# A two-layer Perceiver block: where the second batch's keys and values are projected, and where the key rows are loaded from

## The chip, the cores and the metric

One core of a Trainium2 chip runs one hand-scheduled program. Each engine (TensorE, VectorE, ScalarE, GpSimd, and SyncE, which issues DMAs) has its own instruction list, and semaphores join them. The metric is the device time of one execution in microseconds, as a median over runs.

## What is computed

The reference takes `x` of shape [2, 128, 128] through six residual steps, each behind a LayerNorm: cross-attention to a context, causal self-attention with latent keys, one selected dense layer; then cross-attention, causal self-attention and a routed mixture of experts. The change touches only the two cross-attentions. Cut to what matters:

```python
# ctx: [2, 2048, 128]; 16 heads of 8; two layers, each with its own wk and wv
q = einsum('bfd,dnh->bfnh', layernorm(x), wq) * 8 ** -0.5
k = einsum('btd,dnh->btnh', ctx, wk)
v = einsum('btd,dnh->btnh', ctx, wv)
weights = softmax(einsum('btnh,bfnh->bnft', k, q) + bias, axis=-1)
attn = einsum('bnft,btnh->bfnh', weights, v)
x = x + einsum('bfnh,nhd->bfd', attn, wo)
```

Neither k nor v depends on x, so both can be made at any time before they are used. Keys and queries are each split into three bf16 parts (high, middle, low), so that bf16 matmuls give nearly fp32 scores.

## The kernel before, in words

**Units.** A cross-attention layer (`cross(l)` of each engine) is 16 units: eight pairs of heads of batch 0 (n = 0 to 7), then eight of batch 1 (n = 8 to 15). For a unit, TensorE computes scores twice. Phase A (`a_head`, queries stationary, 512 keys at a time) feeds VectorE's maxima; `put_exp` adds the negated maximum to the query rows; phase B (`b_unit`, keys stationary) gives transposed scores that ScalarE exponentiates (`exp_unit`); `pv_group` multiplies them by the values. Phase A runs ahead: in unit n, quarters k = 0, 1 do the second half of A of unit n+1, and k = 2, 3 the first half of unit n+2. Before unit 0 stands a ramp of six A steps.

**Keys.** `WK` times 512 context rows gives a [128, 512] block in PSUM, a row per head and dimension. For batch 0 (`prep_k`, four blocks) ScalarE, VectorE and GpSimd split it into `kparts`, [128 rows, 3 parts, 4096 keys], bf16. For batch 1 (`ramp_k`) the four blocks are projected between the A steps of the ramp, copied by ScalarE into `s_sb` (`stage_k`), and split by GpSimd alone (`split_k`, four instructions each, one block in each of units 0 to 3). `store_k` writes the parts to a DRAM tensor, `kscr`, and `load_head` fetches for each unit the rows of its two heads into one of four buffers `kpair`: three DMAs a head, with the eight rows of a part repeated 3, 2 and 1 times.

```python
row = a * HOFF + K_BASE[kp]
src = kscr[l, b, kp, p * 2 + a:p * 2 + a + 1, :, :].rearrange("h d t -> (h d) t")
src = src.unsqueeze(1).to_broadcast([HD, times, SK])
eng.dma_start(kpair[u][row:row + times * HD, :], src).then_inc(S(f"k_loaded{u}"), 16)
```

SyncE issues them in the order of the units; the load of unit n waits until phase B of unit n-4 has freed the buffer. For the first unit of layer 0 ScalarE issues the second head's three.

**Values.** `prep_v` projects four tiles of 128 context rows into a PSUM bank (four matmuls; ScalarE copies 512 columns into `v_all`): four calls for batch 0, in the prologue for layer 0 and around self-attention for layer 1. Batch 1's sixteen tiles are `side_v`: two tiles in quarter k = 0 of each of units 0 to 7, a ScalarE copy of 256 columns, and a wait at k = 3.

**Prologue, layer 0.** TensorE: warm-up, `prep_k`, LayerNorm transposes, `query`, four `prep_v`, `place_q` (query rows into four banks), a flag that chooses between a program with mask and one without, `cross(0)`. ScalarE: the copies for these, a sum over the second mask (`flag_f`), its DMAs, two `put_rows`, two logarithm and exponential steps on `gum`, four `stage_k`. VectorE: two `put_rows`, maxima.

**Between the layers.** `norm("n1")`, self-attention, `prep_v(1, 2)` and `(1, 3)`, `norm("n2")`, the dense layer (`ff_out`), `norm("n3")`, `query(1)`, `place_q`, and the ramp of layer 1.

Most of TensorE's instructions are recorded under the helper line L899 (`mm`), and ScalarE's copies under L409.

Of the kernel before, what the change touches and what calls it, by code (L numbers as in the profile page):

```python
# [16 lines left out]
P = 128  # L17
B = 2
H = 16
# [17 lines left out]
RAMP_BANK = (4, 5, 7, 4)  # L37
# [32 lines left out]
def perceiver_kernel(nc, packA, packB, packC, packR, packM, ffnW, ffnb, mask, ctxT, selq_d, rep_d, out):  # L70
    with ExitStack() as ctx:
# [11 lines left out]
        kscr = nc.dram_tensor("k_scratch", (2, B, PARTS, H, HD, SK), BF16, kind="Internal").ap()  # L83

# [125 lines left out]
        def v_bank(l, c):  # L210
            return 7 - c % 2 if l else 2 + c % 2

        def load_head(eng, l, p, b, u, a):

            for kp in range(PARTS):
                times = K_TIMES[kp]
                row = a * HOFF + K_BASE[kp]
                src = kscr[l, b, kp, p * 2 + a:p * 2 + a + 1, :, :].rearrange("h d t -> (h d) t")
                src = src.unsqueeze(1).to_broadcast([HD, times, SK])
                eng.dma_start(kpair[u][row:row + times * HD, :], src).then_inc(S(f"k_loaded{u}"), 16)  # L220

# [4 lines left out]
        def _(sp):  # L226
# [11 lines left out]
            def store_k(l, b, half):  # L238

                sp.wait_ge(S("k_low"), 8 * l + 4 * b + 2 * half + 2)  # L240
                t = half * SK // 2
                for kp in range(PARTS):
                    sp.dma_start(kscr[l, b, kp, :, :, t:t + SK // 2],
                                 kparts[:, kp, b * SK + t:b * SK + t + SK // 2]).then_inc(S(f"k_stored{b}"), 16)

            def load_k(l, p, b, u):
                for a in range(2):
                    load_head(sp, l, p, b, u, a)

            def cross_k(l, n):  # L250
                if n % NP == 0:
                    sp.wait_ge(S(f"k_stored{n // NP}"), 16 * 2 * PARTS * (l + 1))
                if l or n >= U:
                    sp.wait_ge(S("b_done"), 8 * (NN * l + n - U + 1))
                load_k(l, n % NP, n // NP, n % U)
# [5 lines left out]
            load_head(sp, 0, 0, 0, 0, 0)  # L261
            for n in range(1, 3):
                cross_k(0, n)
            sp.dma_start(wB[:, :], packB).then_inc(S("in_B"), 16)
            for n in range(3, 6):
                cross_k(0, n)
            for half in range(2):
                store_k(0, 1, half)
                cross_k(0, 6 + half)
# [12 lines left out]
            for half in range(2):  # L282
                store_k(1, 0, half)
            for n in range(6):
                cross_k(1, n)
            for half in range(2):
                store_k(1, 1, half)
                cross_k(1, 6 + half)
            for n in range(8, NN):
                cross_k(1, n)  # L290
# [6 lines left out]
        def _(pool):  # L297
# [18 lines left out]
            def split_k(l, i):  # L316
# [5 lines left out]
                if l and i == 0:  # L322
                    pool.wait_ge(S("k_stored1"), 16 * 2 * PARTS)
# [10 lines left out]
            def cross(l):  # L334
                g0 = NN * l
                for n in range(NN):
                    g = g0 + n
                    m3 = m_rows[n % 2][:, :].rearrange("q (a r) -> q a r", a=2)
                    pool.wait_ge(S("neg_done"), g + 1)
                    if g >= 2:  # L340
                        pool.wait_ge(S("qe_rows"), g - 1)
                    pool.tensor_copy(m3[:, :, HR], negm[n % 2][:, :]).then_inc(S("m_high"), 1)  # L342
                    pool.wait_ge(S("m_high"), g + 1)
                    pool.tensor_tensor(m3[:, :, HR + 1], negm[n % 2][:, :], m3[:, :, HR], ALU.subtract) \
                        .then_inc(S("m_rows"), 1)
                    if n < 4:
                        split_k(l, n)
# [51 lines left out]
        def _(act):  # L399
# [11 lines left out]
            def prep_k(l, c):  # L411
                act.wait_ge(S("k_proj"), 4 * l + c + 1)
                if l and c == 0:
                    act.wait_ge(S("k_stored0"), 16 * 2 * PARTS)
                copy(kparts[:, 0, c * 512:(c + 1) * 512], bank[:, k_bank(l, c), :]).then_inc(S("k_high"), 1)

            def stage_k(l, i):

                act.wait_ge(S("k_ramp"), 4 * l + i + 1)
                copy(s_sb[:, i, :], bank[:, RAMP_BANK[i], :]).then_inc(S("k_staged"), 1)  # L420

            def prep_v(l, c):
                act.wait_ge(S("v_proj"), 4 * l + c + 1)
                copy(v_all[l][:, 0, c * 4:c * 4 + 4, :, 0:HD],
                     bank[:, v_bank(l, c), :].rearrange("p (k h d) -> p k h d", k=4, h=H)).then_inc(S("v_copied"), 1)

            def side_v(l, i):

                act.wait_ge(S("v_side"), 8 * l + i + 1)
                copy(v_all[l][:, 1, 2 * i:2 * i + 2, :, 0:HD],  # L430
                     bank[:, 6, 256:512].rearrange("p (k h d) -> p k h d", k=2, h=H)).then_inc(S("v_sided"), 1)
# [8 lines left out]

            def cross(l):
                g0 = NN * l

                def put_rows(k):
                    act.wait_ge(S("q_placed"), l + 1)
                    copy(q_rows[:, 2 * k:2 * k + 2, :], bank[:, Q_BANK[k], :].rearrange("p (i q) -> p i q", i=2)) \
                        .then_inc(S("q_rows"), 1)
# [16 lines left out]
                for k in range(2):  # L464
                    put_rows(k)
                if l == 0:
# [4 lines left out]
                for i in range(4):  # L471
                    stage_k(l, i)
                put_qe(0)
                for n in range(NN):
                    for j in range(8):
# [3 lines left out]
                        if j == 3 and n < NP:  # L479
                            side_v(l, n)  # L480
# [58 lines left out]
            for c in range(4):  # L539
                prep_v(0, c)  # L540

            act.wait_ge(S("in_mask1"), 16)
            act.activation(s_sb[:, 0:4, :].rearrange("p w n -> p (w n)"), mask_s[:, 1, :], ACT.Abs,
                           accum_out=flag_f[:, 1:2]).then_inc(S("mask1_sum"), 1)
            act.wait_ge(S("k_stored0"), 16 * 2 * PARTS)
            act.wait_ge(S("k_ones"), U)
            load_head(act, 0, 0, 0, 0, 1)
# [5 lines left out]
            for c in range(2, 4):  # L553
                prep_v(1, c)
            norm("n2")
            norm("n3")
# [27 lines left out]
        def _(dve):  # L584
# [76 lines left out]

            def cross(l):
                g0 = NN * l

                def put_rows(k):
                    dve.wait_ge(S("q_placed"), l + 1)
                    V.tensor_copy(q_rows[:, 2 * k:2 * k + 2, :],
                                  bank[:, Q_BANK[k], :].rearrange("p (i q) -> p i q", i=2)).then_inc(S("q_rows2"), 1)
# [24 lines left out]
                for k in range(2, 4):  # L693
                    put_rows(k)
# [98 lines left out]
            for c in range(4):  # L793
# [4 lines left out]
                            ALU.add, accum_out=flag_f[:, 0:1])  # L798
            dve.wait_ge(S("mask1_sum"), 1)
# [95 lines left out]
        def _(pe):  # L895
# [10 lines left out]
            def ramp_k(l, i):  # L906
# [3 lines left out]
                if i == 3:  # L910
                    pe.wait_ge(S("k_staged"), 4 * l + 1)
                mm(bank[:, RAMP_BANK[i], :], WK[l], ctxT_s[:, (4 + i) * 512:(5 + i) * 512]).then_inc(S("k_ramp"), 1)
# [4 lines left out]
            def prep_v(l, c):  # L917
                if c >= 2:
                    pe.wait_ge(S("v_copied"), 4 * l + c - 1)
                for i in range(4):  # L920
                    last = v_tile(bank[:, v_bank(l, c), i * P:(i + 1) * P], l, 4 * c + i)
                last.then_inc(S("v_proj"), 1)

            def side_v(l, i):

                for t in range(2):
                    last = v_tile(bank[:, 6, 256 + t * P:256 + (t + 1) * P], l, KB + 2 * i + t)
                last.then_inc(S("v_side"), 1)
# [25 lines left out]
            def cross(l, masked):  # L954
# [26 lines left out]
                def b_unit(n, j):  # L981
# [5 lines left out]
                    if n == 0 and j == 0:  # L987
                        pe.wait_ge(S("k_staged"), 4 * (l + 1))
# [10 lines left out]
                def pv_group(n, k):  # L999
# [3 lines left out]
                    if n == NP and k == 0:  # L1003
                        pe.wait_ge(S("v_sided"), 8 * (l + 1))
# [8 lines left out]
                def heads(n):  # L1013

                    pe.wait_ge(S("o_taken"), g0 + n + 1)
# [6 lines left out]
                for i, (n, w) in enumerate([(0, 0), (0, 1), (0, 2), (0, 3), (1, 0), (1, 1)]):  # L1022
# [3 lines left out]
                    if 1 <= i < 5:  # L1026
                        ramp_k(l, i - 1)
                put_exp(0)
                if l == 0:
                    pe.wait_ge(S("in_B"), 16)  # L1030
                for n in range(NN):
                    for k in range(4):
                        an, aw = (n + 1, 2 + k) if k < 2 else (n + 2, k - 2)
                        if k == 3 and n < NP:
                            pe.wait_ge(S("v_sided"), 8 * l + n + 1)
# [8 lines left out]
                        if k == 0 and n < NP:  # L1044
                            side_v(l, n)
# [37 lines left out]
            def self_attention(l):  # L1083
# [10 lines left out]
                if l == 0:  # L1094
                    pe.wait_ge(S("v_copied"), 6)
# [71 lines left out]
            for c in range(4):  # L1167
                prep_v(0, c)
# [3 lines left out]
            place_q()  # L1172
            pe.wait_ge(S("flag_rows"), 1)
# [4 lines left out]
            pe.wait_ge(S("v_copied"), 4)  # L1178
# [16 lines left out]
            prep_v(1, 3)  # L1195
            norm("n2")
# [3 lines left out]
            last.then_inc(S("ff_out"), 1)  # L1200
            norm("n3")
            query(1)
            pe.wait_ge(S("q_split"), 2)
            pe.wait_ge(S("v_copied"), 8)
# [119 lines left out]
```

## Time and profile before

| | us |
|---|---|
| median of 3 runs (340.57 to 342.66) | 340.97 |
| the profiled execution | 341.83 |
| its span, first to last instruction | 340.0 |
| TensorE busy in the span | 290.2 |
| VectorE busy | 241.4 |
| ScalarE busy | 219.4 |
| GpSimd busy | 85.8 |

The mean granted TensorE clock was 0.915 of full speed. All times in the rows count from the start of the span. The table is an average over unlike stages: a prologue to about 26 us, layer 0's cross-attention to 130.5, the small stages to 179.5, layer 1's cross-attention to 280.1, and the tail.

### The profile page before, as it was taken

How to read it: one execution, taken by the hardware profiler on the slowest of the kernel's cores; microseconds unless marked ns; L12 is line 12 of the kernel's file. 1: busy time of each engine (PE TensorE's matmuls, PEld its weight loads, DVE VectorE, ACT ScalarE, POOL GpSimd, SP SyncE). 2: the span in 40 equal slices, each digit the busy share in tenths (PEclk: the TensorE clock that was granted, in tenths of full speed). 3: DMA queues.
4: the chain of work that ended last, by engine and by line, in shares of the span. 5: the costliest groups of instructions: out<-in, count | busy, mean ns of one | idle time of the engine just before them, and what ended most of it. 6: DMA issues, size and time to landing. Idle time of an engine off the chain costs nothing.

```text
span 340.0 us, 9877 instructions
## 1 busy us (share of the span) xinstructions
PE 290.2 (85%) x4098; PEld 189.0 (56%) x4098; DVE 241.4 (71%) x393; ACT 219.4 (65%) x447; POOL 85.8 (25%) x155
## 2 busy tenths in 40 slices
PE   7809899999999997889548899999999984956796
PEld 6602576766666644735412576766766652433655
DVE  4926878788999925566547878888999904694572
ACT  4553788888898872176212788888898880473141
POOL 5500855000000023083000755000000000570033
PEclk9956999999999998797856999999999996999599
DMA  7944226421224504320000026321222000000000
GB/s 255 402 160 152 61 69 239 125 73 61 85 72 117 193 2 185 97 89 2 0 2 0 3 71 209 119 75 59 84 68 76 3 4 0 1 1 2 0 0 17
DMA packets 10544, 27.49 MB, mean 81 GB/s; under 512 B 2193, under 2 KB 3153, under 8 KB 10114
## 3 DMA queue, kind: packets, MB, share of 16 engines
q1 hardware_dynamic: 10424, 26.64, 23.3%
q8 instruction: 34, 0.56, 0.7%
q10 hardware_dynamic: 74, 0.20, 0.2%
q14 instruction: 12, 0.10, 0.1%
HBM read 20.41 MB, written 6.42 MB: 79 GB/s over the span
## 4 chain that ended last, share of the span: by engine, by line
PE 71%; DVE 11%; issue 5%; ACT 4%; SPq 3%; POOL 3%; DMA 3%; DVEq 0%; POOLq 0%
PE bank L899 67%; SPq L220 3%; PE bank L1113 2%; DMA wB<-in_packB 1%; DVE s_mx L744 1%; DMA k_scratch<-kparts 1%; DVE s_sb L750 1%; DVE kparts L643 1%; POOL y L307 1%; ACT probs L461 1%; PE bank L933 1%; DVE k_rest L640 1%; DVE mx L672 1%; POOL s_sb L353 1%; DVE mask_s L755 1%
## 5 line engine op out<-in xcount | busy, mean ns | idle before, releaser
L672 DVE TENSOR_REDUCE mx<-bank 128x2 f32<-128x1024 f32 x128 | 154.5, 1224 | 29.4 <-PE bank L899 27.3
L461 ACT ACTIVATE probs<-bank 128x512 f32<-128x512 f32 x256 | 139.6, 596 | 13.7 <-PE bank L899 8.3
L899 PE MATMUL bank<-q_exp,kpair 64*128 64x128 bf16 x1024 | 84.2, 217 | 1.0 <-DMA wB<-in_packB 0.4
L899 PE MATMUL bank<-kpair,q_rows 64*128 64x512 bf16 x256 | 74.3, 392 | 8.4 <-DMA kpair<-k_scratch 6.9
L899 PE MATMUL bank<-probs,v_all 128*9 128x128 f32 x2048 | 79.9, 274 | 1.1 <-ACT probs L461 1.0
L899 PEld LDWEIGHTS bank<-q_exp,kpair 64*128 64x128 bf16 x1024 | 55.2, 94 | 30.7 <-issue 17.6
L899 PEld LDWEIGHTS bank<-probs,v_all 128*9 128x9 f32 x2048 | 43.1, 90 | 15.5 <-ACT probs L461 4.0
L342 POOL CAST m_rows<-negm 128x2 bf16<-128x2 f32 x32 | 6.1, 192 | 160.4 <-DVE negm L679 160.4
L899 PEld LDWEIGHTS bank<-kpair,q_rows 64*128 64x128 bf16 x256 | 22.7, 94 | 17.6 <-issue 13.0
L409 ACT ACTIVATE s_sb<-bank 128x512 f32<-128x512 f32 x24 | 14.3, 594 | 21.1 <-PE bank L899 21.1
L409 ACT ACTIVATE v_all<-bank 128x256 f32<-128x256 f32 (+1 forms) x26 | 11.9, 456 | 9.6 <-PE bank L899 9.6
L353 POOL TENSOR_SCALAR_AFFINE_SELECT s_sb<-s_sb 128x512 f32<-128x512 f32 x16 | 12.7, 806 | 16.1 <-ACT s_sb L409 16.1
L1113 PE MATMUL bank<-wA,s_sb 128*128 128x128 f32 x64 | 11.2, 302 | 5.6 <-DVE mask_s L755 4.9
L899 PE MATMUL bank<-v_all 128*128 128x512 f32 x32 | 14.9, 597 | 0.7 <-DVE v_all L738 0.6
L409 ACT ACTIVATE o_sb<-bank 128x128 f32<-128x128 f32 x32 | 8.9, 278 | 9.7 <-PE bank L899 9.7
L744 DVE TENSOR_REDUCE s_mx<-s_sb 128x4 f32<-128x512 f32 x16 | 10.6, 684 | 6.1 <-POOL s_sb L353 5.9
L1113 PEld LDWEIGHTS bank<-wA,s_sb 128*128 128x128 f32 x64 | 7.4, 150 | 12.3 <-ACT s_sb L501 10.9
L501 ACT ACTIVATE s_sb<-s_sb 128x512 f32<-128x512 f32 x16 | 10.1, 630 | 6.4 <-POOL s_sb L365 4.7
L307 POOL TENSOR_TENSOR y<-ve,mhalf 128x2 f32<-128x2 f32 x6 | 4.2, 696 | 39.6 <-DVE ve L622 39.6
L933 PE MATMUL bank<-wA,xn 128*128 128x128 f32 x12 | 3.6, 385 | 11.9 <-DVE xn L631 11.9
L409 ACT ACTIVATE xnT<-bank 128x256 f32<-128x256 f32 x6 | 2.3, 384 | 17.5 <-PE bank L933 17.5
L899 PE MATMUL bank<-wB,o_sb 128*128 128x18 f32 x64 | 12.7, 274 | 0.9 <-ACT o_sb L409 0.8
(193 smaller groups left out, 373.7 us busy)
## 6 DMA issues: line engine op xcount, KB each, us to landing
k_scratch<-kparts SPq DMA_DIRECT2D x24, 256.0 KB, 2.7
kpair<-k_scratch SPq DMA_DIRECT2D x63, 96.0 KB
kpair<-k_scratch SPq DMA_DIRECT2D x63, 64.0 KB
ctxT_s<-in_ctxT SPq DMA_DIRECT2D x4, 512.0 KB, 5.9
mask_s<-in_mask SPq DMA_DIRECT2D x2, 1024.0 KB, 10.7
kpair<-k_scratch SPq DMA_DIRECT2D x63, 32.0 KB
wM<-in_packM SPq DMA_DIRECT2D x1, 1728.0 KB, 6.9
wB<-in_packB SPq DMA_DIRECT2D x1, 662.0 KB, 4.8
```

The lines of the kernel that those rows point to most:

```text
L220: eng.dma_start(kpair[u][row:row + times * HD, :], src).then_inc(S(f"k_loaded{u}"), 16)
L307: pool.tensor_tensor(y0[:, :], ve[:, :], mhalf[:, :], ALU.pow).then_inc(S(f"{ph}_y0"), 1)
L342: pool.tensor_copy(m3[:, :, HR], negm[n % 2][:, :]).then_inc(S("m_high"), 1)
L353: pool.affine_select(out=v, in_=v, compare_op=ALU.is_ge, fill=(-BIG if l == 0 else -10000.0), base=0, pattern=[[0, 4], [-1, P]], channel_m ...
L409: return act.activation(dst, src, ACT.Copy, scale=scale)
L461: act.activation(probs[:, j % 4, :], bank[:, 4 + j % 2, :], ACT.Exp).then_inc(S("exp_done"), 1)
L501: act.activation(s_sb[:, w, :], s_sb[:, w, :], ACT.Exp).then_inc(S("s_exp"), 1)
L672: V.tensor_reduce(mx[n % 2][:, w, :], bank[:, 2 * (w % 2):2 * (w % 2) + 2, :], AX.X, ALU.max) \
L744: V.tensor_reduce(s_mx[:, w, :], s_sb[:, w, :].rearrange("p (h k) -> p h k", h=4), AX.X, ALU.max) \
L899: return T.matmul(out_, lhsT=lhsT, rhs=rhs, start=start, stop=stop, **kw)
L933: last = T.transpose(bank[:, 0, b * P:(b + 1) * P], xn[:, b, :], ident)
L1113: last = T.transpose(bank[:, w % 2, h * P:(h + 1) * P], s_sb[:, w, h * P:(h + 1) * P], ident)
```

## The change

- The scratch tensor in DRAM goes, with `store_k`, `load_head` and all waits on `k_stored`. `load_k` reads the same rows from `kparts` in SBUF. SyncE issues all six DMAs of every unit.
- Layer 0's batch 1 keys are projected in the prologue (`early_k`, in the place of the four `prep_v`), and staged there; layer 1's, two blocks after `prep_v(1, 3)` and two after the dense layer.
- GpSimd splits three of the four blocks (layer 0), or two (layer 1), before its first unit, the rest behind the first unit or two.
- `side_v` goes. Eight `prep_v` of four tiles make all values: layer 0 has three before the ramp, four in it and one behind `put_exp(0)`; layer 1 has four before the ramp and four in it.
- In layer 0, `put_rows` stands ahead of the branch, on ScalarE behind the mask sum and ahead of the first three value copies. `packB` is loaded behind unit 1's keys, not unit 2's, and TensorE waits for it at `heads(0)`.

```diff
-            for half in range(2):
-                store_k(0, 0, half)
-            sp.wait_ge(S("k_stored0"), 16 * 2 * PARTS)
+            def load_k(p, b, u):
+                for a in range(2):
+                    h = (2 * p + a) * HD
+                    for kp in range(PARTS):
+                        times = K_TIMES[kp]
+                        row = a * HOFF + K_BASE[kp]
+                        src = kparts[h:h + HD, kp, b * SK:(b + 1) * SK].unsqueeze(1).to_broadcast([HD, times, SK])
+                        sp.dma_start(kpair[u][row:row + times * HD, :], src).then_inc(S(f"k_loaded{u}"), 16)
...
             def cross_k(l, n):
                 if n % NP == 0:
-                    sp.wait_ge(S(f"k_stored{n // NP}"), 16 * 2 * PARTS * (l + 1))
+                    sp.wait_ge(S("k_low"), 8 * l + 4 * (n // NP) + 4)
...
             def cross(l):
                 g0 = NN * l
+                for i in range(4 - K_LATE[l]):
+                    split_k(l, i)
...
-                    if n < 4:
-                        split_k(l, n)
+                    if n < K_LATE[l]:
+                        split_k(l, 4 - K_LATE[l] + n)
...
-                for i in range(4):
-                    stage_k(l, i)
+                for c in range(V_EARLY[l], 8 - (l == 0)):
+                    prep_v(l, c)
                 put_qe(0)
+                if l == 0:
+                    prep_v(0, 7)
...
-            for c in range(4):
-                prep_v(0, c)
...
-            act.wait_ge(S("k_stored0"), 16 * 2 * PARTS)
-            act.wait_ge(S("k_ones"), U)
-            load_head(act, 0, 0, 0, 0, 1)
+            for k in range(2):
+                put_rows(0, k)
+            for c in range(V_EARLY[0]):
+                prep_v(0, c)
...
+            def early_k(l, i):
+                if l == 0:
+                    pe.wait_ge(S(f"in_ctx{2 + i // 2}"), 16)
+                    if i >= 2:
+                        pe.wait_ge(S("k_rest1"), i + 1)
+                elif i >= 2:
+                    pe.wait_ge(S("k_staged"), 4 + i - 1)
+                mm(bank[:, EARLY_BANK[l][i], :], WK[l], ctxT_s[:, (4 + i) * 512:(5 + i) * 512]).then_inc(S("k_ramp"), 1)
...
-                    if n == 0 and j == 0:
-                        pe.wait_ge(S("k_staged"), 4 * (l + 1))
+                    if n == 0 and j < 2:
+                        pe.wait_ge(S("v_copied"), 8 * (l + 1) - (l == 0 and j == 0))
...
                     if 1 <= i < 5:
-                        ramp_k(l, i - 1)
+                        prep_v(l, V_EARLY[l] + i - 1)
                 put_exp(0)
                 if l == 0:
-                    pe.wait_ge(S("in_B"), 16)
+                    prep_v(0, 7)
...
-                        if k == 0 and n < NP:
-                            side_v(l, n)
...
             prep_v(1, 2)
             pe.wait_ge(S("att"), 2)
             prep_v(1, 3)
+            for i in range(2):
+                early_k(1, i)
             norm("n2")
...
             last.then_inc(S("ff_out"), 1)
+            for i in range(2, 4):
+                early_k(1, i)
             norm("n3")
```

## Rows read from the trace of the kernel before

**Rows 1.** The page: busy time of the engines, and the slices.

```profile
PE 290.2 (85%) x4098; PEld 189.0 (56%) x4098; DVE 241.4 (71%) x393; ACT 219.4 (65%) x447; POOL 85.8 (25%) x155
...
PEclk9956999999999998797856999999999996999599
```

**Rows 2.** The chain that ended last, prologue: start, length, what.

```profile
14.06 1.16 POOL kparts L313
...
16.87 3.78 DMA k_scratch<-kparts
```

**Rows 3.** The timeline of the prologue and ramp: start us, us, engine, what.

```profile
10.81 3.79 PE L899 MATMUL bank<-wA,ctxT_s 128*128 128x128 f32 x32
...
16.82 1.91 ACT L543 ACTIVATE s_sb<-mask_s 128x2048 f32<-128x2048 f32 x1 [1.58 <-DMA mask_s<-in_mask]
...
22.71 1.09 ACT L409 ACTIVATE q_rows<-bank 128x512 bf16<-128x512 f32 x2 [3.89 <-issue]
...
26.18 1.04 PE L899 MATMUL bank<-kpair,q_rows 64*128 64x512 bf16 x4 [6.87 <-DMA kpair<-k_scratch]
...
35.92 0.21 PE L899 MATMUL bank<-q_exp,kpair 64*128 64x128 bf16 x1 [0.41 <-DMA wB<-in_packB]
```

**Rows 4.** The timeline of GpSimd in layer 0: parts of a split, then one row a unit.

```profile
35.10 0.61 POOL L324 CAST kparts<-s_sb 128x512 bf16<-128x512 f32 x1
...
37.70 1.16 POOL L331 TENSOR_TENSOR kparts<-k_rest,kparts 128x512 bf16<-128x512 f32 x1
...
75.31 0.19 POOL L342 CAST m_rows<-negm 128x2 bf16<-128x2 f32 x1 [5.53 <-DVE negm L679]
...
81.32 0.19 POOL L342 CAST m_rows<-negm 128x2 bf16<-128x2 f32 x1 [5.54 <-DVE negm L679]
...
108.02 0.19 POOL L342 CAST m_rows<-negm 128x2 bf16<-128x2 f32 x1 [4.86 <-DVE negm L679]
...
113.35 0.19 POOL L342 CAST m_rows<-negm 128x2 bf16<-128x2 f32 x1 [4.86 <-DVE negm L679]
```

**Rows 5.** Groups of copies by form, 36 to 82 us, and prologue: busy, mean ns.

```profile
L409 ACT ACTIVATE v_all<-bank 128x256 f32<-128x256 f32 x8 | 3.2, 394 | 0.0
...
L409 ACT ACTIVATE v_all<-bank 128x512 f32<-128x512 f32 x4 | 2.4, 600 | 1.4 <-PE bank L899 1.4
```

**Rows 6.** SyncE's queue: one unit's six loads.

```profile
52.97 3.84 SPq L220 DMA_DIRECT2D kpair<-k_scratch  x6
```

**Rows 7.** Windows: PE, PEld, DVE, ACT, POOL busy, clock, DMA share, GB/s.

```profile
129.00:130.00 1.00, 0.19 (x8) 0.20 (x12) 0.69 (x1) 0.76 (x2) 0.73 (x1) 1.00 1.00 373
72.00:75.90 3.90, 3.81 (x76) 2.75 (x76) 3.14 (x4) 3.26 (x8) 0.40 (x2) 1.00 0.33 104
```

**Rows 8.** Windows as above, the ramp of layer 0 and the stages before layer 1.

```profile
26.15:31.00 4.85, 4.82 (x10) 1.26 (x10) 3.55 (x3) 1.27 (x3) 0.00 (x0) 0.50 0.35 108
31.10:35.90 4.80, 3.78 (x13) 1.01 (x13) 3.74 (x4) 2.07 (x4) 1.05 (x4) 1.00 0.63 211
...
170.00:172.00 2.00, 0.00 (x0) 0.00 (x0) 1.02 (x8) 0.00 (x0) 0.69 (x1) 0.50 0.00 0
...
181.00:183.00 2.00, 2.00 (x4) 0.10 (x2) 1.52 (x2) 0.41 (x1) 0.00 (x0) 0.50 0.00 0
```

**Rows 9.** The timeline of the stages before layer 1.

```profile
162.72 2.00 PE L899 MATMUL bank<-wB,ctxT_s 128*128 128x128 f32 x16
...
166.77 0.58 PE L933 MATMUL bank<-wA,xn 128*128 128x128 f32 x2 [2.05 <-DVE xn L631]
...
172.39 0.73 PE L933 MATMUL bank<-wA,xn 128*128 128x128 f32 x2 [3.33 <-DVE xn L631]
...
175.73 0.29 DVE L649 CAST q_parts<-q_rest 128x256 bf16<-128x256 f32 x1
```

**Rows 10.** The timeline: the same cast in the prologue, beside GpSimd.

```profile
14.35 1.01 DVE L649 CAST q_parts<-q_rest 128x256 bf16<-128x256 f32 x1
```

**Rows 11.** The timeline of TensorE, phase A of unit 15 in each layer.

```profile
112.72 0.39 PE L899 MATMUL bank<-kpair,q_rows 64*128 64x512 bf16 x1
...
266.09 0.39 PE L899 MATMUL bank<-kpair,q_rows 64*128 64x512 bf16 x1
```

More of the change, by code:

```diff
@@ L281, in _ @@
             sp.dma_start(bsel[:, :], ffnb[bass.ds(idx, 1), :].to_broadcast([P, P])).then_inc(S("in_sel"), 16)
[L282 to L289, printed above, removed]
+            for n in range(NN):
                 cross_k(1, n)
@@ L463, in cross @@
                 k1_after = {(14, 7): 0, (15, 2): 1, (15, 4): 2, (15, 6): 3}
-                for k in range(2):
-                    put_rows(k)
-                if l == 0:
+                if l:
+                    for k in range(2):
+                        put_rows(l, k)
+                else:
                     act.wait_ge(S("gum_sum"), 1)
@@ L554, in _ @@
                 prep_v(1, c)
+            for i in range(2):
+                stage_k(1, i)
             norm("n2")
+            for i in range(2, 4):
+                stage_k(1, i)
             norm("n3")
@@ L691, in divide @@
                             .then_inc(S("o_div"), 1)
-                for k in range(2, 4):
-                    put_rows(k)
+                if l:
+                    for k in range(2, 4):
+                        put_rows(l, k)
                 for w in range(4):
@@ L798, in _ @@
                             ALU.add, accum_out=flag_f[:, 0:1])
+            for k in range(2, 4):
+                put_rows(0, k)
             dve.wait_ge(S("mask1_sum"), 1)
@@ L917, in prep_v @@
             def prep_v(l, c):
-                if c >= 2:
-                    pe.wait_ge(S("v_copied"), 4 * l + c - 1)
+                used = [i for i in range(c) if V_BANK[l][i] == V_BANK[l][c]]
+                if used:
+                    pe.wait_ge(S("v_copied"), 8 * l + used[-1] + 1)
                 for i in range(4):
-                    last = v_tile(bank[:, v_bank(l, c), i * P:(i + 1) * P], l, 4 * c + i)
+                    last = v_tile(bank[:, V_BANK[l][c], i * P:(i + 1) * P], l, 4 * c + i)
                 last.then_inc(S("v_proj"), 1)
[L924 to L928, printed above, removed]
             def transpose_xn(ph):
@@ L1166, in _ @@
             query(0)
-            for c in range(4):
-                prep_v(0, c)
+            for i in range(4):
+                early_k(0, i)
             pe.wait_ge(S("q_split"), 1)
@@ L1172, in _ @@
             place_q()
+            for c in range(V_EARLY[0]):
+                pe.wait_ge(S("k_staged"), c + 1)
+                prep_v(0, c)
+            pe.wait_ge(S("k_staged"), 4)
             pe.wait_ge(S("flag_rows"), 1)
@@ L1195, in _ @@
             prep_v(1, 3)
+            for i in range(2):
+                early_k(1, i)
             norm("n2")
@@ L1200, in _ @@
             last.then_inc(S("ff_out"), 1)
+            for i in range(2, 4):
+                early_k(1, i)
             norm("n3")
```

93 lines of the change are left out of this document (31 added, 62 removed).

## The prediction

> **What bounds the kernel now.** I read the page first, for which engine is nearly full and where it is not; then the chain of work that ended last, for the places where something other than TensorE ends a wait; then the timeline of those places; then windows, for the DMA rate and the clock. The page says TensorE, busy 290.2 of 340.0 us, with slices at a lower clock near the start and around 170 us [rows 1]. Inside the cross-attentions TensorE has no gap, so an instruction taken out of a unit comes off the time. In the prologue it is not TensorE. The chain runs through the last split of a key block (it ends at 15.22), and the store to DRAM (landing at 20.65) [rows 2]; then the loads, until phase A starts at 26.18 after 6.87 us of idleness ended by a load [rows 3].
>
> **Values out of the units.** In the units that carry `side_v`, GpSimd's once-a-unit row comes every 6.01 us (75.31 to 81.32), in later ones every 5.33 (108.02 to 113.35) [rows 4]. The difference is 0.68 us. Seven such intervals stand in a layer, and unit 0 carries one more, which I count at 0.5 because that unit has a late start to hide some of it: 7 x 0.68 + 0.5 = 5.3 a layer, 10.6 in two. Could the first eight units stay at 6.01 for another reason? GpSimd's splits stand in units 0 to 3 only, and units 5 to 7 have the same 6.01 without them, so no. I take 10.6, bounds 9 and 11.
>
> The same values now cost TensorE four `prep_v` a layer in the ramp, in the places of four key blocks. A `prep_v` is eight matmul records, 3.79 / 4 = 0.95 us [rows 3]; `ramp_k` ran about 1.1 at the full clock, so I put the exchange at nothing (bounds -0.5 and +0.5 a layer). ScalarE's copy is 600 ns for 512 columns against the same for a key block; the sixteen 394 ns copies of `side_v` go [rows 5].
>
> **The start of layer 0.** Without store and with the wait on `k_low` at 15.22, SyncE issues unit 0's six loads in 3.84 us [rows 6], done by 19.1. The nearest rows for landing are the DRAM loads, about 2 us from issue: 21. The mask transfers still fill the DMA engines to about 16.7 (ScalarE's wait for the second mask ends at 16.82 [rows 3]), which delays only the first of the six. What is late next is ScalarE, through which all must go now: mask sum and its read-out to 18.83, two `put_rows` in 1.1 (1.09 before), three value copies at 0.60, 21.8. TensorE waits for the third copy ahead of the branch. So phase A starts at 21.8, not 26.18: -4.4. Bounds: -5 and -2 (a load that takes 2 us more). The seven pieces that ScalarE has here were under the DMA wait before; that cover is gone, and each 0.1 us more on it is 0.1 us more on the whole.
>
> Given back: `prep_v(0, 7)` stands between `put_exp(0)` and the first phase B. There TensorE idled 0.41 us for the copy into `q_exp` [rows 3]; with 0.95 us of matmuls it starts 0.5 later, and the second B step waits for ScalarE to copy the last values, 0.3 to 0.4 more: +0.9. `packB` is not waited for there any longer; its wait ended no later than the `q_exp` copy, so that is worth 0. A split takes GpSimd 3.76 us (35.10 to 38.86) [rows 4], so the three run from 15.2 to 26.6; `m_rows` of unit 0 isn't wanted before about 29, so they hide. Queued behind GpSimd's waits is only that, and SyncE's wait for `k_low` of batch 1 comes at unit 8, long after.
>
> The clock: the ramp ran at 0.50, the 1.2 GHz level, until 31, and at 1.00 after [rows 8]; TensorE had idled 6.87 us before it. The new gap is some 2 us, behind three `prep_v`. The 4.85 us at the low level hold ten matmul records, the 4.80 after it thirteen; ten at the high level would take some 3.3 with their waits (an estimate), 1.5 less. I count half, -0.8 (bounds 0 and -1.9). Sum of the start: -4.4 + 0.9 - 0.8 = -4.3.
>
> **Between the layers.** `early_k(1, 0)` and `(1, 1)` take about 0.9 us each at the full clock behind `prep_v(1, 3)`, which ends at 164.7 [rows 9]: 166.5, before the transposes at 166.77. The other two fit between the dense layer's matmuls (to about 169) and the transposes at 172.39 [rows 9], where TensorE does nothing for 3.3 us. If the clock is low there, two blocks take twice the time, some 4 us, and norm n3 comes 0.8 later (its ScalarE copy is queued behind two `stage_k`). For the other sign: the clock was 0.50 from 170 to beyond 183 [rows 8], after that idle stretch, through query, `place_q` and half the ramp; filled, it may stay at 1.00, worth about 0.5 + 0.6 + 1.4 = 2.5. Then GpSimd's two splits now run from 171.4 to 179, beside VectorE's norm and query chain. A cast there took 0.29 us [rows 9]; the same cast in the prologue, with GpSimd working, 1.01 [rows 10]: +0.7, twice that at most. I take half the clock's gain and one such collision: -1.25 + 0.7 = -0.6 (bounds -2.5 and +2.2).
>
> **The loads during the units.** The costliest unknown. Nothing in this trace reads few partitions of SBUF with many DMA engines. A unit's loads move 384 KiB (393 KB): 48 rows of 4 KB for each head. From DRAM they kept pace with SyncE's issuing, 104 GB/s over 3.9 us [rows 7], in a period of 5.33. They may take up to 5.3 us before TensorE notices. From SBUF all bytes of a head come out of eight neighbouring partitions. Below: the DRAM read goes, some tenths of latency, hidden, so 0. Above: four neighbouring partitions give only one engine's rate; the price is the first rival's. I take the lower end: the same loads already write into eight neighbouring rows (the third part, 32 KB) within the 0.6 us between issues, with no lag behind it; that is a write, and short, so my chance for it is no better than two in three.
>
> **Sum.** -10.6 - 4.3 - 0.6 = -15.5. Against the profiled execution: span 340.0 - 15.5 = 324.5, and 341.83 - 15.5 = 326.3; the median of the runs was 0.9 lower: 325.5. I say 326. With the bounds of the terms this case runs from 320 to 332.
>
> **Rivals.** *One: the loads out of eight partitions become the bound (slower).* In the store at 129 us sixteen engines moved 373 GB/s, 23.3 each [rows 7], say 24. If each group of four neighbouring partitions gives one engine's rate, a head's eight give 48 GB/s and a unit's 393 KB take 8.2 us. In layer 0 the loads start behind the masks at 16.7, and unit 15's keys land at 16.7 + 16 x 8.2 + 1 = 149; phase A of unit 15 stood at 112.7 [rows 11]: +36. In layer 1 four units are loaded ahead; unit 4's loads can go at 193, and unit 15's land at 193 + 12 x 8.2 + 2 = 293, against 266.1 [rows 11]: +27. Together 341 + 63 = 404. It decides from 5.33 us a unit (74 GB/s); at 5.9 the gain is gone, and at 6.5 the sums give 122 and 273, +9 and +7: 357. For it: all six loads of a unit go through the same two neighbourhoods one after the other. Against it: what is said above of the writes.
>
> The Trainium skill ("SBUF — State Buffer", section "Door 1: The DMA port swizzle") states just this rule: DMA bandwidth depends on how many of 16 ports the partitions reach, four neighbouring ones (with those 32 further on) share a port, and a port gives about 27 GB/s. By that figure, an estimate, a unit would take 7.2 us and the kernel about 376 us. No row here shows a read that would test it.
>
> *Two: about the same.* The loads take near 5.9 us a unit, or the gain at the units is real and a stall the size of 10 us stands at the start (unit 1's keys, or V behind ScalarE's two steps on `gum`, which now stand ahead of the ramp's value copies): 338 to 344.
>
> *Three: the start is not worth it.* ScalarE's chain and the collisions take back what the store gave: only the 10.6 stay, 330. It is in the first case's range, and counts to it.
>
> **How the numbers follow.** Forecast, with rival three: 0.62. Two: 0.08. One: 0.30, of which 0.12 for partial contention (345 to 362) and 0.18 for the full price. The range reaches from 319 to 361: it holds nearly all of the forecast, rival two and the partial part, and leaves out the full one and small tails, 2 in 10. Both signs hold much, so the forecast's own range stands beside it: 320 to 332. A measurement can tell about 1% here; faster by more 0.63, within 0.07, slower 0.30.
>
> **What would show it.** Right: GpSimd's row every 5.33 us from unit 1 on in both layers; phase A from about 22 us; no TensorE wait ended by `kpair<-kparts` in the units; the granted clock at 1.00 from before 30 us and through 175 to 183. Rival one shows as a period of 7 us or more in all units from the third on, TensorE waits for `kpair`, a DMA share that stays up through the unit and a rate near 50 GB/s. What makes the prediction wrong otherwise: VectorE or ScalarE as the limit once `side_v` is gone from the first eight units, or a norm n3 pushed back by staging copies.

## The result, and the profile after

| | before | after |
|---|---|---|
| median of 10 runs each, same chip, us | 342.57 (340.57 to 345.27) | 368.23 (367.32 to 372.94) |
| the profiled execution | 341.83 | 370.67 |
| its span | 340.0 | 368.7 |

The changed kernel is slower: ratio 1.0738, 95% interval 1.0700 to 1.0776. The forecast was 326 us, faster. The page after (busy time, and the slices), which answers to [rows 1]:

```profile
PE 299.3 (81%) x4098; PEld 194.1 (53%) x4098; DVE 244.5 (66%) x393; ACT 220.4 (60%) x439; POOL 86.1 (23%) x155
...
PEclk9967999989999998596975899999999999699689
DMA  7845444544444710443000034444444400000000
GB/s 252 293 62 126 56 66 62 83 63 62 60 65 63 206 46 9 57 61 47 0 2 0 0 44 61 65 62 57 65 63 66 55 2 2 0 1 2 0 0 16
```

TensorE has 9 us more of busy time in a span 29 us longer, so most of the loss is waiting. The third line says what on: the DMA share stands at 4 or 5 tenths through nearly all of both cross-attentions, and the rate beside it mostly at 56 to 66 GB/s. The list of TensorE's waits (what it waited for: us in total, times, longest) names it:

```profile
PE bank L874 <- DMA kpair<-kparts: 20.9, 21, 2.4
PE bank L905 <- DVE xn L602: 10.8, 5, 3.4
PE bank L874 <- issue: 9.4, 1, 9.4
```

The timeline of GpSimd's once-a-unit row after, against [rows 4]:

```profile
46.91 0.19 POOL L315 CAST m_rows<-negm 128x2 bf16<-128x2 f32 x1 [4.86 <-DVE negm L651]
...
52.25 0.19 POOL L315 CAST m_rows<-negm 128x2 bf16<-128x2 f32 x1 [4.86 <-DVE negm L651]
...
64.37 0.19 POOL L315 CAST m_rows<-negm 128x2 bf16<-128x2 f32 x1 [6.11 <-DVE negm L651]
...
70.86 0.19 POOL L315 CAST m_rows<-negm 128x2 bf16<-128x2 f32 x1 [6.02 <-DVE negm L651]
...
77.39 0.19 POOL L315 CAST m_rows<-negm 128x2 bf16<-128x2 f32 x1 [6.05 <-DVE negm L651]
...
86.70 0.19 POOL L315 CAST m_rows<-negm 128x2 bf16<-128x2 f32 x1 [8.84 <-DVE negm L651]
```

The first interval, 5.34 us, is the forecast one: as long as loads are ahead, `side_v` is gone and its 0.68 us are gained. Then the period goes to 6.5 us. Each such unit begins with a TensorE wait for its keys:

```profile
64.96 0.39 PE L874 MATMUL bank<-kpair,q_rows 64*128 64x512 bf16 x2 [0.85 <-DMA kpair<-kparts]
...
71.49 0.39 PE L874 MATMUL bank<-kpair,q_rows 64*128 64x512 bf16 x2 [0.88 <-DMA kpair<-kparts]
...
79.58 0.39 PE L874 MATMUL bank<-kpair,q_rows 64*128 64x512 bf16 x2 [2.44 <-DMA kpair<-kparts]
```

SyncE's own queue shows why: 48 loads, eight units, take 52.02 us to issue, 6.50 a unit, where a unit's six took 3.84 before [rows 6]. SyncE hardly pauses in that stretch: one issue takes 1.14 us in the median, against 0.66 before.

```profile
70.59 52.02 SPq L235 DMA_DIRECT2D kpair<-kparts  x48
```

To put the loss in its stages I took four marks from the timeline of TensorE: the first phase A of layer 0, the last `wB,o_sb` matmul of its cross-attention, and the same two of layer 1. What lies behind the last mark is 59.6 us in both kernels. The stretches between marks, in us, for all kernels of this study (the experiments are told below), each from one profiled execution:

| kernel | first phase A | layer 0 | between | layer 1 |
|---|---|---|---|---|
| before | 26.2 | 104.7 | 48.7 | 100.9 |
| after | 28.6 | 115.4 | 54.1 | 111.0 |
| after, loads from DRAM | 29.0 | 100.6 | 52.2 | 96.4 |
| before, loads from SBUF | 29.7 | 126.9 | 48.4 | 114.6 |
| after, key rows 2 apart | 27.2 | 101.0 | 52.9 | 97.2 |
| after, key rows 4 apart | 25.3 | 100.8 | 51.3 | 96.5 |
| after, heads in turn | 28.2 | 101.5 | 52.1 | 96.4 |
| heads in turn, late splits | 27.7 | 100.9 | 47.5 | 96.5 |
| 4 apart, late splits | 27.6 | 100.2 | 47.1 | 95.1 |
| 4 apart, late splits in both layers | 26.7 | 100.4 | 47.5 | 95.1 |
| after, no branch | 24.1 | 119.1 | 52.2 | 110.1 |
| 4 apart, no branch | 23.2 | 100.8 | 52.3 | 96.4 |

After against before: +2.4 at the start, +10.7 in layer 0, +5.4 between, +10.1 in layer 1, together the 28.7 us between the two spans but for rounding. How far one execution can be from another shows in two rows: "4 apart" and "4 apart, late splits" are the same program up to layer 1, and their first phase A stands at 25.3 and 27.6.

### The profile page after: what moved, and what is told of

The parts are those of the page before. It is cut to its first block, busy times and chain, and to the rows that moved or that the text cites. A ratio compares the mean times of both kernels' runs of the same rounds, so it can differ in the third digit from the quotient of the medians.

```text
span 368.7 us, 9846 instructions
## 1 busy us (share of the span) xinstructions
PE 299.3 (81%) x4098; PEld 194.1 (53%) x4098; DVE 244.5 (66%) x393; ACT 220.4 (60%) x439; POOL 86.1 (23%) x155
## 4 chain that ended last, share of the span: by engine, by line
PE 44%; SPq 16%; DMA 15%; DVE 11%; issue 6%; ACT 4%; POOL 3%; DVEq 0%; POOLq 0%
PE bank L874 41%; SPq L235 15%; DMA kpair<-kparts 14%; DMA ctxT_s<-in_ctxT 2%; PE bank L1081 2%; DVE s_mx L717 1%; DVE s_sb L723 1%; ACT probs L427 1%; POOL y L280 1%; DVE xn L602 1%; PE bank L905 1%; DVE mx L644 1%; DVE mask_s L728 1%; POOL s_sb L326 1%; POOL s_sb L338 0%
## 5 line engine op out<-in xcount | busy, mean ns | idle before, releaser
L644 DVE TENSOR_REDUCE mx<-bank 128x2 f32<-128x1024 f32 x128 | 154.4, 1224 | 53.7 <-PE bank L874 51.3
L427 ACT ACTIVATE probs<-bank 128x512 f32<-128x512 f32 x256 | 142.0, 596 | 41.1 <-PE bank L874 37.2
L874 PE MATMUL bank<-kpair,q_rows 64*128 64x512 bf16 x256 | 70.7, 398 | 31.9 <-DMA kpair<-kparts 20.9
L874 PE MATMUL bank<-q_exp,kpair 64*128 64x128 bf16 x1024 | 89.7, 219 | 1.3 <-ACT probs L427 0.5
L874 PE MATMUL bank<-probs,v_all 128*9 128x128 f32 x2048 | 81.7, 278 | 1.1 <-ACT probs L427 1.0
L874 PEld LDWEIGHTS bank<-q_exp,kpair 64*128 64x128 bf16 x1024 | 58.0, 95 | 35.3 <-issue 14.9
L874 PEld LDWEIGHTS bank<-kpair,q_rows 64*128 64x128 bf16 x256 | 20.8, 94 | 37.2 <-DMA kpair<-kparts 24.5
L382 ACT ACTIVATE v_all<-bank 128x512 f32<-128x512 f32 (+1 forms) x18 | 10.1, 576 | 26.9 <-PE bank L874 26.9
L1081 PE MATMUL bank<-wA,s_sb 128*128 128x128 f32 x64 | 12.1, 320 | 5.8 <-DVE mask_s L728 5.1
L468 ACT ACTIVATE s_sb<-s_sb 128x512 f32<-128x512 f32 x16 | 10.1, 629 | 6.6 <-POOL s_sb L338 4.7
L382 ACT ACTIVATE q_exp<-bank 128x128 bf16<-128x128 f32 x32 | 8.9, 279 | 6.2 <-PE bank L874 6.1
L874 PE MATMUL bank<-xnT,wM 128*128 128x256 f32 x36 | 12.0, 484 | 0.8 <-DVE v_all L861 0.8
```

The source lines that it names most:

```text
L382: return act.activation(dst, src, ACT.Copy, scale=scale)
L427: act.activation(probs[:, j % 4, :], bank[:, 4 + j % 2, :], ACT.Exp).then_inc(S("exp_done"), 1)
L468: act.activation(s_sb[:, w, :], s_sb[:, w, :], ACT.Exp).then_inc(S("s_exp"), 1)
L644: V.tensor_reduce(mx[n % 2][:, w, :], bank[:, 2 * (w % 2):2 * (w % 2) + 2, :], AX.X, ALU.max) \
L874: return T.matmul(out_, lhsT=lhsT, rhs=rhs, start=start, stop=stop, **kw)
L1081: last = T.transpose(bank[:, w % 2, h * P:(h + 1) * P], s_sb[:, w, h * P:(h + 1) * P], ident)
```

## The experiments

**1. Where the eight rows of a head stand.** If the loads are slow because a head's eight rows are neighbours, then putting the rows apart must end it with everything else kept. The columns of the key weights are reordered, so that the projection itself puts a head's rows two or four partitions apart; the loads take them with a step. The bytes, the packets and the order of issue stay.

```diff
-                    h = (2 * p + a) * HD
+                    h = 2 * p + a
+                    first = 32 * (h // 4) + h % 4
...
-                        src = kparts[h:h + HD, kp, b * SK:(b + 1) * SK].unsqueeze(1).to_broadcast([HD, times, SK])
+                        src = kparts[first:first + 29:4, kp, b * SK:(b + 1) * SK].unsqueeze(1).to_broadcast([HD, times, SK])
...
+    order = [(4 * (r // 32) + r % 4) * HD + r % 32 // 4 for r in range(P)]
```

The second one has `first = 16 * (h // 2) + h % 2` and a step of 2.

> The changed kernel with the columns of the key weights in another order, so that a head's eight key rows stand four partitions apart (0, 4, ..., 28) in place of next to each other; bytes, DMAs and all else as in the changed kernel. Theory N (neighbours: eight DMA engines reading two groups of four neighbouring partitions share the rate of two): a unit's loads drop from 6.5 us to the 3.9 us of their issue, units run at 5.33 us, the kernel at 330 to 338 us. Theory S (any read of repeated rows out of SBUF is slow): 368 us, units still 6.5 us.

> As before, but the eight rows stand two partitions apart (0, 2, ..., 14): four groups of four neighbours are touched in place of two. Theory N: half the sharing, so a unit's loads take at least 6.5 / 2 = 3.3 us of reading, below their issue time: the same time as rows_step4 within 1%, with DMA packets that take about half as long as in the changed kernel (DMA share per byte between the two). Theory S: 368 us.

Measured: four apart 336.44 us, ratio 0.9811 (0.9767 to 0.9854); two apart 338.33 us, ratio 0.9864 (0.9816 to 0.9912). A change in which partitions a row stands on, and in nothing else, takes some 30 us off. Theory N holds in both. The 393 KB of a unit are the same in all. Windows of equal units of layer 0 (PE, PEld, DVE, ACT, POOL busy, clock, DMA share, GB/s); after:

```profile
93.00:102.00 9.00, 8.13 (x164) 5.46 (x161) 6.97 (x7) 6.78 (x14) 0.39 (x2) 1.00 0.48 61
```

two apart:

```profile
93.00:102.00 9.00, 8.99 (x186) 6.13 (x186) 8.38 (x9) 7.99 (x17) 0.79 (x4) 1.00 0.34 75
```

four apart:

```profile
93.00:102.00 9.00, 9.00 (x186) 6.39 (x188) 8.42 (x9) 8.31 (x19) 0.40 (x2) 1.00 0.20 74
```

Rate over share and over 16 engines is what one engine moves while it has a packet: 61 / (0.48 x 16) = 7.9 GB/s after, 75 / (0.34 x 16) = 13.8 two apart, 74 / (0.20 x 16) = 23.1 four apart. A head's rows lie in two, four and eight groups of four partitions in the three kernels, and the rate goes up with the groups. The last agrees with the 23.3 of [rows 7]. The packets say the same: one of 4 KB took 0.622 us in the median after, 0.319 two apart, 0.161 four apart, and 0.159 from DRAM in the kernel before (72 to 106 us of each trace). That is near 4 : 2 : 1, as if the rows that share a group of four took turns.

**2. The same source in the kernel before.** Only the source of the loads is changed; stores to DRAM, `side_v` and the waits stay.

```diff
-                src = kscr[l, b, kp, p * 2 + a:p * 2 + a + 1, :, :].rearrange("h d t -> (h d) t")
-                src = src.unsqueeze(1).to_broadcast([HD, times, SK])
+                h = (2 * p + a) * HD
+                src = kparts[h:h + HD, kp, b * SK:(b + 1) * SK].unsqueeze(1).to_broadcast([HD, times, SK])
```

> The kernel before with one line changed: its loads read the eight neighbouring rows of kparts in SBUF; the stores to DRAM, now unread, and all waits stay. If the loads alone explain the loss: units of 6.5 us in both layers, about +12 us in layer 0 and +9 in layer 1, 362 to 368 us. If the new schedule (projections, splits, V in the ramps) is to blame: 343 us.

Measured: 382.22 us, ratio 1.1154 (1.1101 to 1.1206). The source alone costs 39 us, more than both had put on it. The gaps between GpSimd's rows show where: some 9 to 11 us at four places (38.44 to 49.82, 73.86 to 83.98, 91.31 to 100.25, 241.69 to 253.14). In the first TensorE waits 5.9 us for `packB`, which stands behind the loads in SyncE's queue. At two others the stores of batch 1's keys share that queue with the loads; that these stores are the cause of the surplus is argued from their place, not shown.

**3. The changed schedule with the DRAM tensor kept.** The other half of the change: all of its new order, but stores and loads through DRAM.

> The changed kernel's schedule with the loads as before: key parts are stored to DRAM and read from there. If the loads alone explain the loss: the forecast 10.6 us of the values minus 3 us of collisions before layer 1, and the old start: 332 to 336 us. If the schedule is to blame: 355 to 368 us.

Measured: 339.76 us, ratio 0.9909 (0.9878 to 0.9939). Without the SBUF source the change gains 1%. The units run as forecast (100.6 and 96.4); the range given was missed because phase A began at 29.0 and the stretch between layers was 52.2. These two became experiments 4 and 5.

**4. The start.** In the changed kernel phase A of unit 0 begins at 28.60, behind 9.42 us of idle time that no recorded event ends. The timelines of TensorE and ScalarE:

```profile
28.60 1.04 PE L874 MATMUL bank<-kpair,q_rows 64*128 64x512 bf16 x4 [9.42 <-issue]
```

```profile
18.38 1.07 ACT L382 ACTIVATE q_rows<-bank 128x512 bf16<-128x512 f32 x2
19.34 1.57 ACT L382 ACTIVATE v_all<-bank 128x512 f32<-128x512 f32 x3
20.93 1.28 ACT L435 ACT_TABLE_LOAD   x1
```

ScalarE is done with everything TensorE waits for at 20.9, and the keys have landed at 23.23, as the chain shows; 5.4 us are left.

```profile
19.04 4.19 DMA kpair<-kparts
23.23 5.37 issue
```

In the record of the queue that fetches instructions a packet of 16 KB lies at 26.02 in this kernel, and at 22.70 with the rows four apart, whose phase A is at 25.28. In all seven kernels with the branch whose phase A no recorded event releases, it begins 1.5 to 1.7 us after the end of such a packet. So the suspect is the code behind the branch between the masked and the unmasked program. The test leaves the masked program and the branch out (the mask of this data needs neither):

```diff
-            with pe.If(entries > 0):
-                cross(0, True)
-            with pe.Else():
-                cross(0, False)
+            cross(0, False)
```

> The changed kernel without the branch: TensorE goes straight into the program without mask (the one with mask is left out; the flag is still computed and waited for). Theory B (what TensorE waits for ahead of phase A is the code behind the branch, whose fetch by DMA comes late among the key loads): phase A starts when unit 0's keys have landed, at 23.3 to 24 us and not at 28.6. The units are bound by the loads, so the kernel gains less, 1 to 5 us: 363 to 367. Rival (a load or a copy is what it waits for): 28.6 us and 368.

> rows_step4 without the branch, in the same way. Theory B: phase A starts at 21 to 22 us, not at 25.3, and the kernel gains 3 to 4.5 us: 332 to 333. Rival: 25.3 us and 336.

Measured: without the branch, the changed kernel has phase A at 24.11, ended by the keys' DMA, and takes 367.6 us, ratio 1.0671 (1.0607 to 1.0735), an interval that overlaps the changed kernel's: no gain in the whole is told apart. With the rows four apart: 334.42 us, ratio 0.9678 (0.9608 to 0.9747), and no fetch near 22 us. Phase A is at 23.18 there, later than the 21 to 22 that theory B gave: ScalarE's third value copy ended only at 21.77, since the second mask came 1.1 us later than in the kernel with the branch, and 1.4 us more have no recorded event.

```profile
24.11 1.04 PE L874 MATMUL bank<-kpair,q_rows 64*128 64x512 bf16 x4 [4.17 <-DMA kpair<-kparts]
```

So the start is 4.5 us earlier without the branch in one and 2.1 in the other. The second figure is soft: the same start with the branch stood at 27.56 in another kernel, which would make it 4.4. Steadier is the time from when keys and copies are there to phase A: 5.4 and 4.4 us with the branch, 0 and 1.4 without. In the kernel before nothing of this shows, since the last wait there ended on a DMA [rows 3]; a fetch of 16 KB ended at 22.7 there, and if it is the branch's, 1.7 us later is still ahead of 26.18. Note the first of the two: of 4.5 us gained at the start only 0.8 are left at the end of layer 0 (143.19 against 144.00), because the loads set that end. That is the mark of a bound elsewhere. What of the branch costs the time, the fetch or something else in it, isn't told apart.

**5. GpSimd's splits between the layers.** With the bound gone the stretch was still 51.3 us against 48.7. The timelines after, VectorE and GpSimd:

```profile
187.72 1.01 DVE L600 SCALAR_TENSOR_TENSOR rstd<-yt,y 128x2 f32<-128x2 f32 x1
188.76 1.94 DVE L602 TENSOR_SCALAR xn<-wA,mv,rstd 128x128 f32<-128x128 f32 x2
```

```profile
187.56 1.15 POOL L297 TENSOR_TENSOR k_rest<-s_sb,kparts 128x512 f32<-128x512 f32 x1
188.78 0.61 POOL L300 CAST kparts<-k_rest 128x512 bf16<-128x512 f32 x1
```

A step on two numbers a row takes VectorE 1.01 us beside GpSimd; with the rows four apart it is the same (1.00 and 1.94). The edit, on the kernel with the rows four apart, puts all four splits of layer 1 behind its first units:

```diff
-K_LATE = (1, 2)
+K_LATE = (1, 4)
```

> rows_step4 with K_LATE[1] = 4: in layer 1 GpSimd splits no block before unit 0 and one in each of units 0 to 3, as in the kernel before. Theory G (GpSimd's splits hold up VectorE's norm n3 and query casts): the transposes of norm n3 come 1.7 us behind GpSimd's power again and not 3.3 and 4.5 us, the stretch from the end of layer 0 to phase A of layer 1 is 2.5 to 3.3 us shorter than in rows_step4, the kernel at 333 to 334 us. Rival (VectorE slow for another reason, or the splits then delay the first units): 336 us, no change.

Measured: 333.4 us, ratio 0.9687 (0.9636 to 0.9738), the lowest median of all kernels here, before and after among them. The same two steps now:

```profile
167.83 0.16 DVE L601 SCALAR_TENSOR_TENSOR rstd<-yt,y 128x2 f32<-128x2 f32 x1
168.03 0.60 DVE L603 TENSOR_SCALAR xn<-wA,mv,rstd 128x128 f32<-128x128 f32 x2
```

The stretch went from 51.3 to 47.1, 4.2 us, more than the 2.5 to 3.3 expected, and the two steps are 2.2 of it. The next run puts off layer 0's splits as well, `K_LATE = (4, 4)`.

> rows_step4 with K_LATE = (4, 4): GpSimd splits one block behind each of units 0 to 3 in both layers. Theory G: layer 1 as in step4_late_splits (333.4); in layer 0 the early splits stood beside the mask sum and the waits for code and keys, so moving them gives 0 to 0.5 us: 333. Rival (they held up query's cast and the start in layer 0 too): 331 or less.

Measured: 335.06 us, ratio 0.972 (0.9654 to 0.9787), not told apart from 0.9687; its profiled span, 329.4, is that of the other, 329.6. What the splits ahead of unit 0 of layer 0 cost, if anything, can't be measured here.

**6. The order of the loads, for a rival of the mechanism.** Experiment 1 shows that the place of the rows matters, but not whether each transfer is slow by itself whatever stands beside it, or whether what is full is the group of partitions that one head's transfers share. Here the rows stay neighbours, and the six loads of a unit are issued with the two heads in turn, part by part.

```diff
-                for a in range(2):
-                    h = (2 * p + a) * HD
-                    for kp in range(PARTS):
+                for kp in range(PARTS):
+                    for a in range(2):
+                        h = (2 * p + a) * HD
```

> The changed kernel, rows next to each other again, but the six loads of a unit issued with the two heads in turn (part by part) in place of one head after the other. If the sharing is between engines that read the same four partitions at the same moment, and each engine takes its packets in the order of issue, the engines stay in step and nothing changes: units 6.5 us, 368 us. If alternating the heads spreads the reads over twice as many partitions: up to 32 us less, 336 us.

Measured: 339.77 us, ratio 0.9896 (0.9843 to 0.9949). My theory had said no change (368), and fell; the rival's 336 was right to 4 us. Two swapped lines give back 28.5 us of the median, more than the 25.7 by which the change had made it slower. Its window, and SyncE's queue:

```profile
93.00:102.00 9.00, 8.99 (x188) 6.27 (x185) 8.48 (x9) 8.04 (x18) 0.80 (x4) 1.00 0.42 79
```

```profile
65.86 41.51 SPq L235 DMA_DIRECT2D kpair<-kparts  x48
```

TensorE is never without keys in the units (8.99 of 9.00). The second row reads as 5.19 us a unit, but it isn't what the loads need: it holds SyncE's waits between units, and is 41.48 with the rows four apart and 43.10 in the kernel before. How near the loads are to their limit shows in the share of the time in which any of their 4 KB packets is in flight (72 to 106 us): 100% after, 98% with the heads in turn, 78% two apart, 48% four apart, 65% in the kernel before. So there is enough here, and little to spare. An engine moves 79 / (0.42 x 16) = 11.8 GB/s while it has a packet, near the 13.8 of rows two apart. So in the issued order of the change three transfers in a row went through one head's eight partitions while the neighbours' eight stood idle; in turn, two transfers that follow each other use four groups of four. This explains experiments 1 and 6 together. It rests on the rates; which transfers overlapped at a moment is not shown.

**7. Both cheap edits together**, the heads in turn and `K_LATE = (1, 4)`, on the changed kernel.

> The changed kernel with the two edits that need no new layout: a unit's six loads issued with the two heads in turn, and all four of GpSimd's splits of layer 1 behind its first units (none before the first). If what holds the alternated kernel at 339.8 us is not the loads any more but the stretch between the layers, this gives back there what it gave with the spread rows (4 to 5 us of the stretch): a ratio near 0.975 to 0.98, some 335 to 336 us, SyncE's 48 loads still in about 41.5 us (5.2 a unit), and no TensorE wait for kpair in the units. Rival: alternating leaves the loads just short of their need (a DMA share of 0.44 against 0.23 with the spread rows over 64 to 86 us), so that with a shorter stretch before layer 1, or the units no longer held back by the splits, a wait for kpair comes up in layer 1 and the time stays at 339 to 341, ratio 0.99.

Measured: 335.1 us, ratio 0.9754 (0.9711 to 0.9797). The stretch between the layers is 47.5 (from 52.1), and the layers stay at 100.9 and 96.5 with no TensorE wait for `kpair` among the seven longest. Its interval overlaps that of the rows four apart with late splits, so the permutation of the weights isn't shown to be worth more than the order of issue.

## Why the prediction was wrong, step by step

**The step that failed** is "I take the lower end" for the loads. The lower end was 0, and the runs put on that source 28.5 us in the changed schedule (368.23 against 339.76 with DRAM; beside their own runs of before, ratios 1.0738 and 0.9909). The ground given for 0 was bad: the third part's writes into eight neighbouring rows are 32 KB and stand alone among larger transfers, while reads of one head are 192 KB in a row. A short transfer between others shows no sharing. Rival one named mechanism, sign and signs to look for (waits for `kpair`, a share that stays up, near 50 GB/s), and had 0.30; with no row on the trace's side for the read, the chances should have been near even, and 326 was no safer than it.

**Rival one's price.** It took one engine's rate for each group of four partitions, 48 GB/s for a head. The loads gave 393 KB / 6.5 us = 60.5 GB/s, above it. Four packets of 4 KB in 0.622 us are 26 GB/s a group, 53 for a head, so a part of the packets was faster, it seems where at a change of head two transfers overlap across other groups (that they do is what experiment 6 suggests). At 6.5 the prediction's sum for layer 0, +9, was near the +10.7 measured; layer 1's +7 was +10.1. It gave 357 because it had no loss at the start or between the layers, and no further stalls.

The Trainium skill ("SBUF — State Buffer", section "Door 1: The DMA port swizzle") says that transfers are bounded by how many of 16 ports the partitions reach, four neighbours to a port. Experiment 1 agrees: 7.9, 13.8 and 23.1 GB/s per engine for two, four and eight groups. By its figure of about 27 GB/s a port, the estimate was 7.2 us a unit and some 376 us; measured were 6.5 and 368.2.

**Values out of the units: right in kind, a little small.** With the bound gone (rows four apart) layer 0 takes 3.9 us less than before and layer 1 4.4, against the forecast 5.3 each. The interval from unit 1's row to unit 8's fell by 4.6, from 42.07 to 37.47, close to 7 x 0.68 = 4.8. What was over-counted is unit 0, where I had put 0.5 of gain. In layer 1, where no `prep_v` stands in that interval, it went from 4.52 to 4.45. In layer 0 it became longer, 5.08 against 4.56; `prep_v(0, 7)` is in it, which the prediction had booked at +0.9 under the start.

**The start: wrong.** ScalarE's chain ended at 20.9, earlier than the 21.8 worked out, but phase A came at 28.60, +2.4 and not -4.4. The forecast named the wait on the third copy as the last. Behind it stood TensorE's passage through the branch, which no recorded wait of the kernel before had shown. Without the branch phase A is at 24.11, still 2.3 late, and there it is the keys that come last: first in the queue, they already read out of neighbouring partitions. The clock was to gain 0.8 by a shorter gap ahead of phase A. The gap was 9.42 us, longer than the 6.87 of before, and the ramp began at the low level again; yet the level rose sooner after phase A's start (a mean of 0.61 over its first 4.8 us, 0.50 before), and from phase A to unit 0's GpSimd row it took 7.91 us, 8.51 before. So some 0.6 came in the ramp, where the four `prep_v` in the place of key blocks are too, and not by the mechanism forecast.

**Between the layers: wrong sign.** -0.6 was forecast, +5.4 came. The collision of VectorE with GpSimd, counted once at 0.7, is most of it: late splits take 4.2 us off the stretch with the rows four apart and 4.6 with the heads in turn, and the norm's chain, not only the query's cast, was in it. With late splits the stretch is 1.2 to 1.6 below that of before; the clock's gain and earlier keys may be in that, which wasn't tried apart. With early splits it is 51.3 to 52.9 in six kernels, in one of them with the loads as the bound (52.2, no branch). The 54.1 of the changed kernel stands above these, and why stays open. Its granted clock in the first 12.5 us after layer 0 is 0.59, where it is 0.73 before:

```profile
143.70:156.20 12.50, 10.85 (x40) 8.22 (x41) 4.80 (x22) 2.21 (x5) 2.90 (x4) 0.59 0.40 46
```

But it is 0.59 too with the rows four apart and no branch (123.70 to 136.20), whose loads are no bound and whose stretch is 52.3. So no run ties the low clock to the loads.

**A wait ahead of a lower clock.** The longest wait for keys is 2.44 us, before 79.58. The two windows around it:

```profile
78.00:80.00 2.00, 0.42 (x6) 0.30 (x6) 0.00 (x0) 0.00 (x0) 0.00 (x0) 1.00 0.50 64
80.00:84.00 4.00, 4.00 (x60) 2.33 (x58) 2.45 (x2) 2.09 (x5) 0.00 (x0) 0.57 0.48 58
```

TensorE, busy 0.42 of 2 us, then runs at a granted clock of 0.57 for 4 us, mostly at the 1.2 GHz level, and this unit took 9.31 us (77.39 to 86.70), 2.8 more than the load period. That the wait brings the lower clock isn't shown: in the changed kernel without the branch a wait of 2.23 us before 65.92 is followed by 1.00 (66 to 74 us), and one of 2.21 us before 79.10 by 0.50 (78.44 to 85 us).

## What to carry to other kernels

When a load's source moves from DRAM to SBUF, count the partitions that it reads and how many transfers in a row read the same ones: a rate seen with a DRAM source says nothing on it. If they must be few, issue the transfers so that neighbours in the queue use different partitions, or lay the rows apart when they are made; both are edits of a line or two, and both took the change here from 7% slower to 1 or 2% faster. A wait that is to be removed may hide another that ends before it and has no row of its own, a branch for instance; and work given to GpSimd in a stage where VectorE works alone on the path is not free.

## What the hardware showed that I had not expected

- The order of issue alone, with the same bytes from the same partitions, moved a unit's loads from 6.50 us to no more than TensorE's 5.34 a unit, and the kernel from 368.2 to 339.8 us.
- The DMA share doesn't say how near a queue is to its limit: it was 0.48 where the loads were the bound, and 0.42 where TensorE never waited for them. In the changed kernel's trace (72 to 106 us) eight of the loads' 4 KB packets are in flight at once for 65% of the time and more than eight for under 1%, so for these eight-row loads a share of 0.5 was the top.
- A queue that is full slows its issuer: SyncE took 6.50 us for six loads that took 3.84 before.
- With the branch TensorE began phase A 4.4 to 6.3 us after keys and copies were there, in seven kernels; without it 0 and 1.4 us after. Which part of the branch takes the time isn't told apart; a fetch of 16 KB ends 1.5 to 1.7 us before each of the seven starts.
